# One loop over all blocks on TensorE, in place of a loop per head pair with its last two blocks written out

### What does this kernel compute?

```python
mixed = jnp.einsum('bsh,ch->bsc', x, W_qkv)
z = jnp.einsum('bsh,vh->bsv', x, W_z)
...
A = -(jnp.einsum('bhnid,bhnjd->bhnij', k_beta, kc) * decay) * strict
Tm = jax.scipy.linalg.solve_triangular(eye - A, jnp.broadcast_to(eye, A.shape), lower=True, unit_diagonal=True)
...
def step(St, inp):
    q_i, k_i, u_i, kcd_i, dec_i, g_i = inp
    attn = jnp.einsum('bhid,bhjd->bhij', q_i, k_i) * dec_i
    v_new = u_i - jnp.einsum('bhid,bhdv->bhiv', kcd_i, St)
    inter = jnp.einsum('bhid,bhdv->bhiv', q_i * jnp.exp(g_i)[..., None], St)
    out_i = inter + jnp.einsum('bhij,bhjv->bhiv', attn, v_new)
    g_last = g_i[..., -1]
    St_new = St * jnp.exp(g_last)[..., None, None] + jnp.einsum('bhid,bhiv->bhdv', k_i * jnp.exp(g_last[..., None] - g_i)[..., None], v_new)
    return (St_new, out_i)
...
return jnp.einsum('bsv,hv->bsh', normed.reshape(Bs, Ss, VAL_DIM), W_out)
```

### What does the change do?

TensorE no longer uses `per_pair`. Its 128 blocks are 64 trips of one loop over two blocks, and `hint_back_edge=True` places an instruction at the head of each trip that announces the branch at its end. The pair and the block within it are worked out from the block number by division and remainder, and the two waits for weights that stood in the written-out blocks alone now stand in every block. The other engines keep their loops.

```diff
-            def project_out(st, pair):
-                pe.wait_ge(s["w_out_in"], 16 * (pair + 1))
+            def project_out(st, n):
+                pe.wait_ge(s["w_out_in"], 16 * (n // NB) + 16)
...
-            def body(pair, rr, n, odd, crossing, last):
+            def body(n, odd):
                 m, q, st, slot = n + 1, 1 - odd, 2 * n, 2 * odd
-                rr2 = rr + 2 - NB if crossing else rr + 2
-                rr1 = 0 if last else rr + 1
+
+                rr2, pair2 = (n + 2) % NB, (n + 2) // NB
+                rr1, pair1 = (n + 1) % NB, (n + 1) // NB
                 pe.wait_ge(s["s_updated"], st + 1)
                 gram(m, q)
...
-                if crossing and not last:
-                    pe.wait_ge(s["w_in"], 16 * (pair + 2))
+                pe.wait_ge(s["w_in"], 16 * pair2 + 16)
...
-                if last:
-                    pe.wait_ge(s["w_z_in"], 16 * (pair + 2))
+                pe.wait_ge(s["w_z_in"], 16 * pair1 + 16)
...
-                project_out(st, pair)
+                project_out(st, n)
...
-                project_out(st + 1, pair)
-
-            per_pair(pe, body)
+                project_out(st + 1, n)
+
+            with nc.Fori(0, pairs * NB // 2, engines=[mybir.EngineType.PE], hint_back_edge=True) as two:
+                for odd in range(2):
+                    body(2 * two + odd, odd)
```

### What did one profiled run look like?

One profiled execution on the slowest core, in us unless ns is written; L12 is line 12 of the kernel. 1 busy time (PEld: TensorE's weight loads), 2 busy tenths in 40 slices (PEclk: granted clock), 3 DMA queues, 4 the chain that ended last, 5 costly groups with the idle time before them and its releaser, 6 DMA issues. The chain is left out here.

```text
span 3688.0 us, 146134 instructions
## 1 busy us (share of the span) xinstructions
PE 3218.2 (87%) x55296; PEld 2524.7 (68%) x55296; DVE 2401.3 (65%) x5828; ACT 1953.6 (53%) x5384; POOL 1877.3 (51%) x3982
## 2 busy tenths in 40 slices
PE   3699899999999989999999999999999999945870
PEld 2577777777777777777777777777777777732650
DVE  2466677766676767766777776766767776766114
ACT  2365556655565656555656565655566665540000
POOL 1355555545455555545555555555545555530773
PEclk8799999999999999999999999999999999967555
DMA  9101010101011011101011111011111010102555
GB/s 118 41 19 31 16 31 18 30 17 27 23 24 23 24 21 24 25 18 29 17 31 17 31 19 28 19 27 18 31 20 27 18 28 19 28 12 58 124 125 118
DMA packets 114134, 126.99 MB, mean 34 GB/s; under 512 B 17140, under 2 KB 105684, under 8 KB 113236
## 3 DMA queue, kind: packets, MB, share of 16 engines
q1 hardware_dynamic: 107608, 113.78, 14.3%
q0 software_dynamic: 6144, 7.09, 1.2%
HBM read 103.00 MB, written 17.01 MB: 33 GB/s over the span
## 5 line engine op out<-in xcount | busy, mean ns | idle before, releaser
L858 DVE SCALAR_TENSOR_TENSOR conv<-raw,conv_w,conv 128x256 f32<-128x256 f32 x1560 | 784.4, 503 | 156.9 <-ACT conv L736 119.8
L496 PE MATMUL bank<-xT,w_proj 128*128 (+1 forms) x2080 | 578.0, 402 | 44.9 <-DMA w_proj<-in_w_proj 44.9
L910 DVE TENSOR_TENSOR plus_one<-rounds,ident_half 128x256 f32<-128x256 f32 x774 | 386.6, 500 | 311.8 <-ACT rounds L776 310.2
L1093 POOL TENSOR_TENSOR core_ms<-core_ss,q_scale 128x2 f32<-128x2 f32 x256 | 50.1, 196 | 1022.2 <-ACT squares L789 1022.2
L771 ACT COPY rounds<-pair_bank 128x256 f32<-128x256 f32 x129 | 48.0, 372 | 801.9 <-PE pair_bank L557 801.9
L575 PE MATMUL pair_bank<-rounds 64*64 64x64 f32 x18576 | 456.9, 225 | 7.0 <-ACT rounds L776 3.0
L575 PEld LDWEIGHTS pair_bank<-rounds 64*64 64x64 f32 x18576 | 372.7, 134 | 100.2 <-issue 100.2
L496 PEld LDWEIGHTS bank<-xT,w_proj 128*128 128x128 f32 x2080 | 366.4, 196 | 106.7 <-issue 65.8
L776 ACT COPY rounds<-pair_bank 128x768 f32<-128x768 f32 x516 | 417.7, 809 | 16.5 <-PE pair_bank L575 7.4
L1041 POOL TENSOR_TENSOR rn<-ssq,pow_half 128x8 f32<-128x8 f32 x130 | 212.7, 1636 | 248.7 <-DVE ssq L887 248.7
L643 PE MATMUL bank<-w_out,gated 128*128 128x256 f32 x1024 | 285.7, 401 | 35.5 <-DVE gated L940 35.5
(11 more groups left out here) (275 smaller groups left out, 7013.8 us busy)
## 6 DMA issues: line engine op xcount, KB each, us to landing
e_blk<-e_rows SPq DMA_DIRECT2D x260, 128.0 KB, 4.0
g_blk<-g_rows SPq DMA_DIRECT2D x262, 64.0 KB, 3.5
w_gate_up<-in_w_gate_up SPq DMA_DIRECT2D x64, 192.0 KB, 2.8
w_proj<-in_w_proj SPq DMA_DIRECT2D x17, 512.0 KB, 4.0
table<-zeros_wide SPq DMA_DIRECT2D x32, 262.0 KB, 9.5
part<-table SPq DMA_DIRECT2D x32, 256.0 KB, 10.8
w_down<-in_w_down SPq DMA_DIRECT2D x16, 384.0 KB, 5.3
w_z<-in_w_proj SPq DMA_DIRECT2D x17, 256.0 KB, 3.0
```

Of the source, the lines that this page charges most:

```text
L496: mm = te.matmul(bank[bk][:, place * 2 * BLK:(place + 1) * 2 * BLK], w, k.xT[:, kt, bass.ds(rr * 2, 2)].rearrange("p c b i -> p b c i"), s ...
L858: v.scalar_tensor_tensor(out=conv[:, t], in0=raw[:, t, :, w:w + BLK], scalar=conv_w[:, t, w:w + 1], in1=conv[:, t], op0=ALU.mult, op1=ALU. ...
L910: v.tensor_tensor(plus_one[:].rearrange("p b s x -> p (b s) x"), rounds[:, i % 2, :, :, L_].rearrange("p b s x -> p (b s) x"), k.ident_hal ...
```

### How long did it take before?

| what | value |
|---|---|
| time, median of three | 3700.82 us |
| the profiled execution: time, span | 3689.77 us, 3688.0 us |
| TensorE matmul busy (PE) | 3218.2 us, 87% of the span |
| VectorE, ScalarE, GpSimd busy | 65%, 53%, 51% |
| mean granted TensorE clock | 0.92 of full |
| instruction fetches (queue q8) | 366 packets, 6.00 MB |

### What was predicted before the run?

The prediction took TensorE to bound the kernel, with about 190 us of excess over undisturbed blocks; it took 155 us as the gain, the added work mostly hidden, and predicted 3545 us, 80% range 3495 to 3640 us.

### Did it help?

New time over old: 0.949, so faster.

The changed kernel takes 3518.77 us (median of four runs, 3504.18 to 3537.36) against 3708.28 us for the kernel before in the same comparison: a ratio of 0.949, 95% interval 0.943 to 0.956, or 189.5 us less. The profiled execution has a span of 3504.5 us, against 3688.0 before.

The account below looks back on a forecast made before the run.

Parts of the forecast that it names:

- Blocks are 1.5 us longer than an undisturbed one, 128 times, about 190 us: TensorE's attention blocks: 128 intervals of 24.2 us against 22.7 us undisturbed, an excess of about 190 us.
- Nearly all 28 waits go: First matmul of a block: nearly all 28 TensorE waits for its own instructions, 97.6 us, were expected to go.
- A stall costs between 3.5 and 7 us, of which 155 us in all were taken: Around the 28 waits: 98 us at 3.5 us each, 196 us at 7 us; 155 us taken.
- The added waits and the block arithmetic are hidden: TensorE's blocks: two already met waits each, plus division and remainder in registers, mostly hidden by its queue.
- Code that has just run stays at hand, and the two written-out blocks are what pushes it out: TensorE's loops: waits eight blocks apart read as jumps to a head pair's start; jumps inside the three-trip loop show none.
- The other side, a body that no longer stays at hand, about 3900 us: TensorE's new loop: all 63 jumps stall at 6 us, 380 us against 170; slower by over 1%: chance 0.08.

Follow-up runs that it names:

- the announced one of 2085: Changed kernel, announced loop of two blocks, with a long-met wait repeated 22 times wherever it stood once: 4968.9 us.
- 3553 instructions: Changed kernel with four blocks in a trip, 32 trips, announcement kept: 3669.04 us.
- 1905 instructions: Changed kernel, announced loop of two blocks, with a long-met wait repeated ten times wherever it stood once: 3799.56 us.

### Why was the prediction right, and where it was not?

The forecast was 3545 us, faster, by the stalls at the loop's jumps going away; 3518.8 was measured. The main cause of the gain is just that: TensorE's jumps back stopped stalling, since its loop is now short enough to stay (no packet in the 63 trips after its first) and its jump is announced. In the kernel before, 28 of its 47 jumps (15 to the next pair, 13 of 32 inside the inner loop) stalled for 6.0 us each, 168.6 us together; after, none of 63 does, and the attention stage shrinks by 182 us.

- *Blocks are 1.5 us longer than an undisturbed one, 128 times, about 190 us.* One of the 128 intervals is not a block: the first, of 31 us, is the set-up ahead of the loop. Over the 127 others the excess is 184 us, 168.6 at the jumps and 15.6 elsewhere, so the sum was close all the same.
- *Nearly all 28 waits go.* All went: 97.6 us of waits for issue at the first matmul of a block became nothing, and 366 packets of instructions became 16. At each of the 28 a packet had started 0.5 to 1.7 us after the branch; at the 19 jumps without a wait none did before TensorE went on. So the waits go with instructions being fetched.
- *A stall costs between 3.5 and 7 us, of which 155 us in all were taken.* This term was too small. The cost is 6.0 us: 4.06 in the block before the jump, most of it the wait, and 1.96 behind it. In the stall read in full the granted clock was 0.50 behind some 3 us of almost no work and was back at 1.00 some 7 us later. Of the remaining 13.5 us (182.1 - 168.6) most lies where TensorE waited for VectorE's sum in the matrix inversion: 19 blocks away from the stalls have such a wait and are 12.0 us longer together. These waits fell from 20.5 us in 45 to 5.7 us in 3; why they went with the stalls isn't shown.
- *The added waits and the block arithmetic are hidden.* So they are: an ordinary block takes 22.72 us after, 22.71 before. The new body in the old loops, unannounced, took 3701.45 us (ratio to before 1.011, 1.003 to 1.018), so the body itself brings nothing.
- *Code that has just run stays at hand, and the two written-out blocks are what pushes it out.* This step failed. It was read from one pair whose inner jumps showed no stall; over the trace 13 of 32 inner jumps did stall, of a loop of two blocks that had just run. And the loop of two blocks with nothing written out, but without its announcement, took 3746.73 us in one execution (34 of 63 jumps stalled, 322 packets) and 3507.47 us in another. So the short loop alone can have the whole gain, by the time of the second execution, but does not hold it. With the announcement, to which the forecast gave no price, no jump back of a two-block loop stalled in the executions profiled: 0 of 63 in the changed kernel, and 0 of 32 in the old inner loop, where 13 of 32 did without. That the time came out is in part luck: by this step alone the announcement could have been left out.
- *The other side, a body that no longer stays at hand, about 3900 us.* This did not happen in the changed kernel, but the run without the announcement shows that the danger was real, at 3746 us.

What held the gain in every execution measured is both parts together. The announcement without the shortening, added to the old loops, left the 15 jumps to the next pair stalling and reached 3601.55 us (ratio 0.985). With the announcement and four blocks in a trip, 31 of 31 jumps stalled and the kernel took 3669.04 us. The shortening without the announcement gave 3507 or 3746 us. The waits of the loop of four blocks have their packets as the 28 before have: at 28 of the 31 jumps a packet starts 0.9 to 1.1 us after the branch, and at the other three, whose waits are 1.6 to 1.8 us in place of 2.7 to 3.2, one starts 0.1 to 0.3 us before it. Of the changed kernel's 16 packets of 16.4 KB six came during the first trip of its loop, and none during the 63 trips after it.

What stays open is, first, by which mechanism the unannounced loop of two blocks is fetched again in some executions. That loop, of 1780 instructions, took 9.0 packets a stall, as many as the announced one of 2085 took in a trip, and at 20 of its 34 stalls a packet had started within 0.2 us before the branch; but at the other 14 none had for 5 us, and what a packet holds is not shown. Second, at which length the announcement stops helping. At 3553 instructions it did nothing for the jump; at 2085, in a kernel slowed by repeated waits, no stall was seen although the loop was fetched in every trip. Third, how often the stalls come without the announcement: each trace is of one execution. Beside them, four executions of the changed kernel took 3504.18 to 3537.36 us, and of four without the announcement two took over 3745 us.

### What carries over to other kernels?

When the first instruction of a loop waits for "issue" at some trips, count the instruction queue's packets: the kernels with such waits had 249 to 489 of them here, the changed kernel 16. Make the loop short enough to stay (here announced loops of 1781 and 1905 instructions stayed, one of 2085 did not), in place of writing its special cases out, and announce its jump as well. Here the announcement alone left 84 us of stalls, and the short loop alone 228 us in the execution profiled. Price a stall with the slower clock behind it, not by the idle time alone: here 6.0 us for 3.5 us of waiting, with the clock at 0.50 for 3.4 or 6.8 us.

### What did the runs show of the hardware that was not expected?

- The unannounced loop of 1780 instructions, which stays when it is announced (1781, 16 packets), behaves differently from one execution to the next: 3507.47, 3511.52, 3745.66 and 3746.73 us for one kernel on one chip.
- Waits that are long met cost nothing here in small numbers, and much in large ones. Two more a block leave it at 22.72 us (22.71 before). 62 more instructions a block, (1905 - 1781) / 2, cost 2.3 us a block, and 152 cost 11.3 us, seen as waits for issue ahead of the inversion's matmuls. Each takes 0.106 us of the sequencer. With the 152 TensorE's matmuls are busy for 73% of the span, against 90% in the changed kernel.
- A loop that is fetched anew in every trip need not stall at its jump: with 2085 instructions, announced, and 9.0 packets a trip, none of 63 jumps did.
